# Regrouping GpSimd's scatters over the scan steps and moving eight embedding gathers into a scan, in a Mamba and mixture-of-experts layer

## The diff under test

The scatters of scans 2 to 6 no longer go one behind each of steps 0 to 7 but behind steps 0 (two), 3, 5, 11, 12 and 14 (two); those of the last scan behind steps 0 (two), 2 (three), 11, 12 and 13. Within a step the accumulating DMA is now issued ahead of the scatter. Of the 32 gathers, 24 are still issued at the start; the last eight, for chunks 6 and 7, go into scan 1 (which has no scatters) at the same places, with a semaphore of their own, for which ScalarE waits before it first reads these rows.

```diff
-SCATTERS = {n: n for n in range(2 * TPC)}
+SCATTERS = {0: (0, 1), 3: (2,), 5: (3,), 11: (4,), 12: (5,), 14: (6, 7)}
+LAST_SCATTERS = {0: (0, 1), 2: (2, 3, 4), 11: (5,), 12: (6,), 13: (7,)}
+GATHERED_LATE = 2 * TPC
...
-        gathered = [sem(f"gathered{k}") for k in range(4)]
+        gathered = [sem(f"gathered{k}") for k in range(5)]
...
+            def gather(g, landed):
+
+                nc.gpsimd.indirect_dma_start(
+                    h_all[:, g, :], None, emb, bass.IndirectOffsetOnAxis(ids_sb[:, g:g + 1].bitcast(U32), 0),
+                    bounds_check=VOCAB - 1, oob_is_err=False).then_inc(landed, 16)
...
-            for g in range(GT):
+            for g in range(GT - GATHERED_LATE):
...
-                nc.gpsimd.indirect_dma_start(
-                    h_all[:, g, :], None, emb, bass.IndirectOffsetOnAxis(ids_sb[:, g:g + 1].bitcast(U32), 0),
-                    bounds_check=VOCAB - 1, oob_is_err=False).then_inc(gathered[min(g // TPC, 3)], 16)
+                gather(g, gathered[min(g // TPC, 3)])
...
+                    if c + 1 < NCH and n in (9, 11, 12):
+                        add_term(c + 1, (9, 11, 12).index(n))
                     if c > 1:
-                        if n in SCATTERS:
-                            scatter(c - 2, SCATTERS[n])
-                    if c + 1 < NCH:
-                        if n in (9, 11, 12):
-                            add_term(c + 1, (9, 11, 12).index(n))
+                        for k in (LAST_SCATTERS if c == NCH - 1 else SCATTERS).get(n, ()):
+                            scatter(c - 2, k)
+                    if c == 1:
+                        for k in SCATTERS.get(n, ()):
+                            gather(GT - GATHERED_LATE + k, gathered[4])
...
                 if c == 3:
-                    act.wait_ge(gathered[3], 16 * (GT - 3 * TPC))
+                    act.wait_ge(gathered[3], 16 * (GT - GATHERED_LATE - 3 * TPC))
+                if c == NCH - 2:
+                    act.wait_ge(gathered[4], 16 * GATHERED_LATE)
```

## What the kernel has to compute

```python
h = W[x]                                            # x: (4, 1024) ids of 8000
# Mamba block, on _layernorm(h)
xin, res = split(layernorm(xn, ln_w, ln_b) @ in_proj_w.T)
xin = silu(causal_conv4(xin) + conv_b)
dt, Bm, Cm = split(xin @ x_proj_w.T)
delta = softplus(dt @ dt_proj_w.T + dt_proj_b)
# for each t:  h = exp(delta*A) * h + delta*B*u ;  y = sum_n h * C
h = h + ((y + u * Dv) * silu(res)) @ out_proj_w.T
# experts, on _layernorm(h)
probs = softmax(tokens @ router_w); topw, topi = top_k(probs, 2)
out = sum_e gates[:, e] * (silu(tokens @ w1[e]) @ w2[e])
h = h + residual + out
```

## Baseline

| | before |
|---|---|
| median of 3 runs | 1161.13 us (1160.9 to 1162.07) |
| the profiled execution's own time | 1164.07 us |
| its span | 1162.3 us |
| TensorE busy | 1042.7 us (90%) |
| VectorE busy | 843.7 us (73%) |
| GpSimd busy | 733.4 us (63%) |
| ScalarE busy | 691.8 us (60%) |
| 126 products `hc` on GpSimd (line 628) | 433.1 us, 3437 ns each |
| 128 products `dbu` on VectorE (line 1611) | 249.6 us, 1950 ns each |
| 64 scatters (line 603) | 122.1 us, 1908 ns each |
| GpSimd idle ahead of `hc`, ended by `dbu` | 175.1 us |

### One profiled run, no edit

How to read it: one execution, slowest core, us unless ns; L and a number is a source line. 1 busy time by engine, 2 the same in 40 slices (tenths; PEclk the granted TensorE clock), 3 DMA queues, 4 the chain that set the end, 5 groups by cost and what they waited for, 6 DMA issues and landing times.

```text
span 1162.3 us, 14167 instructions
## 1 busy us (share of the span) xinstructions
PE 1042.7 (90%) x4364; PEld 613.3 (53%) x4364; DVE 843.7 (73%) x1112; ACT 691.8 (60%) x1347; POOL 733.4 (63%) x335
## 2 busy tenths in 40 slices
PE   9978899999989889898988985867999999999995
PEld 3332353444435335344333532423798898899885
DVE  7879999999999999999999999999341111111111
ACT  2767679758758767866864874554553444444440
POOL 5877656679759758858975976786334433333333
PEclk9989999999899999999999997888999999999998
DMA  2323532723723453372373345266178888778862
GB/s 56 92 91 99 166 106 86 197 83 98 183 91 126 116 150 110 97 192 83 112 176 93 125 126 158 88 182 166 47 188 200 197 208 190 193 191 208 199 165 24
DMA packets 103052, 158.58 MB, mean 136 GB/s; under 512 B 11218, under 2 KB 82338, under 8 KB 102976
## 3 DMA queue, kind: packets, MB, share of 16 engines
q1 hardware_dynamic: 84976, 127.58, 37.6%
q0 software_dynamic: 18000, 30.08, 13.9%
HBM read 126.03 MB, written 18.21 MB: 124 GB/s over the span
## 4 chain that ended last, share of the span: by engine, by line
PE 29%; POOL 28%; issue 25%; DVE 12%; DMA 2%; ACT 1%; SPq 1%; POOLq 0%; DVEq 0%
POOL hc L628 21%; PE hp L1327 12%; PE yp L1347 7%; POOL lists L603 6%; DVE hst L1594 6%; PE work L1347 5%; DVE dbu L1611 4%; PE tr L1305 2%; PE decay_ps L1075 1%; DMA delta<-du 1%; POOL delta L583 1%; DMA c_bc<-c_scratch 0%; DMA delta<-sp_one 0%; SPq L432 0%; PE work L1179 0%
## 5 line engine op out<-in xcount | busy, mean ns | idle before, releaser
L628 POOL TENSOR_TENSOR hc<-hst,c_bc 128x1536 f32<-128x1536 f32 x126 | 433.1, 3437 | 177.9 <-DVE dbu L1611 175.1
L1200 PE MATMUL y_ps<-hc,ident 128*128 128x512 f32 x756 | 389.1, 655 | 86.8 <-POOL hc L628 86.5
L913 ACT ACTIVATE decay_ps<-delta,a_neg 128x512 f32<-128x512 f32 x384 | 260.1, 688 | 214.0 <-DVE hst L1594 212.8
L1200 PEld LDWEIGHTS y_ps<-hc,ident 128*128 128x128 f32 x756 | 147.0, 205 | 290.0 <-issue 166.0
L1611 DVE TENSOR_TENSOR dbu<-du,b_bc 128x1536 f32<-128x1536 f32 x128 | 249.6, 1950 | 1.6 <-DVE du L1472 1.2
L1594 DVE TENSOR_TENSOR_SCAN hst<-decay_ps,h_last,dbu 128x512 f32<-128x512 f32 x192 | 232.7, 1267 | 3.1 <-ACT decay_ps L913 0.7
L656 POOL DMA_INDIRECT out<-ys,token x72 | 111.8, 1553 | 194.9 <-DMA out<-ys,token 88.2
L1594 DVE TENSOR_TENSOR_SCAN hst<-decay_ps,dbu 128x512 f32<-128x512 f32 x192 | 220.9, 1206 | 8.8 <-issue 5.7
L1032 ACT ACTIVATE xp<-tr,affine 64x256 f32<-64x256 f32 (+3 forms) x160 | 77.4, 535 | 137.2 <-PE tr L1305 136.6
L1327 PE MATMUL hp<-xp,w_sb 64*128 64x256 f32 (+1 forms) x1440 | 151.2, 361 | 0.0
L603 POOL DMA_INDIRECT lists<-row,slot x64 | 122.1, 1908 | 21.9 <-issue 12.2
(11 more groups left out here) (232 smaller groups left out, 997.5 us busy)
## 6 DMA issues: line engine op xcount, KB each, us to landing
b_bc<-b_scratch SPq DMA_DIRECT2D x64, 512.0 KB, 4.4
c_bc<-c_scratch SPq DMA_DIRECT2D x64, 512.0 KB, 5.4
w_sb<-w SPq DMA_DIRECT2D x40, 576.0 KB, 5.6
w_sb<-w SPq DMA_DIRECT2D x40, 288.0 KB, 4.2
w_sb<-w SPq DMA_DIRECT2D x40, 192.0 KB, 4.0
xt<-lists SPq DMA_DIRECT2D x32, 197.0 KB, 4.8
delta<-du POOLq DMA_DIRECT2D x7, 768.0 KB, 6.8
delta<-sp_one POOLq DMA_DIRECT2D x7, 768.0 KB, 6.0
```

Of the source, the lines that this page charges most:

```text
L628: nc.gpsimd.tensor_tensor(hc[:, n % HS, :, :], hst[:, n % 2, :, :], c_bc[:, (n // CG) % 2, n % CG:n % CG + 1, :].broadcast_to([P, MT, CH]) ...
L913: nc.scalar.activation(decay_ps[:, m, :], delta[:, s, m, :], ACT.Exp, scale=a_neg[:, m, n:n + 1]).then_inc(decay_ready, 1)
L1200: mm = nc.tensor.matmul(y_ps[:, m, :], ident[:, :], hc[:, n % HS, m, :], start=False, stop=(n == N - 1))
```

## A guess before measuring

The prediction took VectorE's scans to bind the edited stretch, with hc and dbu taking turns and scatters waiting for dbu. Its terms, 6 + 1.5 + 1 - 3.2 = 5.3 us less, gave 1155.8 us, range 1151.5 to 1161.

## Measured

The edit saved 1.6% of the run time.

The changed kernel takes 1143.74 us (median; 1142.4 to 1144.18) where the kernel before takes 1161.6 us in the same comparison: ratio 0.9842, 95% interval 0.9825 to 0.9859, so 17.9 us less, more than three times the gain that was forecast. The prediction had the direction; its range (1151.5 to 1161) did not hold the time.

The account below looks back on a forecast made before the run.

Parts of the forecast that it names:

- scans 2 to 6, scatters moved: Scatter cost falls from about 5.2 us a scan to 3.9, a gain of 1.3, some 6 us in five scans.
- the last scan, scatters moved: In the last scan, the scatters' new places gain about 1.5 us.
- the start, eight gathers fewer: At the kernel's start, the last gather began as c_bc landed, so hc starts only its 1.01 us sooner.
- scan 1, eight gathers more: In scan 1, the eight added gathers cost about as much as scatters, 3.2 us.
- what a scatter does that has begun first: Beside side work: two scatters outlast the gate; one begun there and outlasting it still pays, 0.87 us at step 0.
- the second scatter of step 0: Behind step 0, after the change: it pays 0.87 us, since two scatters outlast the gate.
- the one of step 11: At step 11 the accumulating DMA's issue goes first and uses up the side work's room: it pays 0.7 us.
- one of the pair of step 14: At step 14, one of the two scatters pays 0.7 us.
- the scatters' cost before the change: In each of scans 2 to 6, seven of eight scatters pay: about 5.2 us, part hidden under ScalarE's silu work.
- Step 12: At step 12 the accumulating DMA's issue goes first and uses up the side work's room: the scatter pays 0.8 us.
- Step 3: The scatter of step 3 falls into the silu gap (GpSimd idle 2.51 us) and pays about 0.1 us.
- Step 5: The scatter of step 5 pays 0.7 us after the change.

## Review

### Why the prediction was wrong, and where it was right

The change regroups the scatters of a scan beside VectorE's side work and takes eight gathers out of the start. In each of a scan's 16 steps VectorE ends with the product dbu for the next step, and GpSimd then multiplies the scanned values by C (hc) and issues what DMAs it has; both products read two inputs from SBUF. The forecast was a gain of 5.3 us; measured were 17.9.

| | forecast, us | by the traces, us |
|---|---|---|
| scans 2 to 6, scatters moved | -6 | -14.7 |
| the last scan, scatters moved | -1.5 | -2.5 |
| the start, eight gathers fewer | -1 | -5.5 |
| scan 1, eight gathers more | +3.2 | +0.8 |

The last column adds up to 21.9. Behind the scans the changed kernel took 1.7 us more, and the profiled execution of the kernel before was 2.5 us above its median, which leads to the 17.9 of the medians.

**Main cause of the gain: most moved scatters became free, since they now begin ahead of dbu.** Of the 56 scatters and moved gathers in the changed kernel's scans, 16 were still held, where 41 of the 48 scatters had been before. A scatter (an indirect DMA's issue on GpSimd) that begins while VectorE runs dbu is held until dbu ends and takes some 0.9 us more behind it; hc and the next dbu follow late, and a step takes 5.98 us instead of 5.14 in the even scans and 5.31 in the odd ones. One that begins ahead of dbu, by as little as 0.07 us, takes 0.97 us and holds nobody: scans 2 to 6 together last 14.7 us less than before, the last scan 2.5. The proof is a kernel that left every scatter where it was and only added a 0.39 us reduction on VectorE ahead of dbu: with 35 operations more, it was 15.5 us faster than the kernel before (ratio 0.9866, interval 0.9834 to 0.9897), and its scans 2 to 6 lasted 14.5 us less, as the reduction let the scatter begin first. With the scatters' places changed and the gathers left at the start, the kernel had the ratio 0.9866 too.

**The step that failed: what a scatter does that has begun first.** The prediction saw that a scatter beside dbu costs 0.87 us and that one beside the gate is free, and concluded that it needs its whole length of side work beside it; so it charged the second scatter of step 0, the one of step 11 and one of the pair of step 14 with 0.7 to 0.87 us each. All three cost nothing. In even scans the stretch behind step 0 takes 6.81 us with two scatters as it did with one; in scan 1, where gathers were added and nothing was there before, the stretch behind step 11 takes 6.79 us against 6.81 and that behind step 14 9.04 against 9.04. The scatters in the old trace did not tell the two readings apart: there each free one ended before dbu began, and none had begun just ahead of one. Two gathers of the opening gave a hint: the one of 57.03 us, 1.01 us long, ran 0.10 us into the dbu of 57.94, which showed 1.73 us all the same.

**A second size that was off, the other way.** The prediction took the scatters' cost before the change as 5.2 us in each scan. In the odd scans it was less: scan 3, with eight scatters, lasted 97.18 us, and scan 1, with none, 93.19, so 4.0 us. So there was less to win there than the prediction had it, and the free scatters gave more than the total shows.

**What was right.** The cost of a scatter that does lose the race, in the even scans (0.87 us forecast; a step with one took 5.98 us and a plain one 5.14; in the odd scans the plain one took 5.31, so that it cost 0.67). Step 12, where the accumulating DMA's issue goes first and puts the scatter 0.84 us behind dbu: 0.8 us forecast; in scan 1, with a gather there, the stretch grew by 0.89 and the next shrank by 0.14. Step 3, whose delay falls into ScalarE's silu work: 0.1 us forecast; in scan 1 the two stretches behind steps 3 and 4 take 11.33 us against 11.27. Step 5 was forecast at 0.7 everywhere; it is paid in the even scans (in scan 4 the scatter begins 0.12 us behind dbu and the stretch takes 6.11 us) and in scan 5 (6.35 us). It is not paid in scans 1 and 3, where the gather begins 0.16 us and the scatter 0.14 us ahead, and the stretch takes 5.57 and 5.56 us against 5.54 in scan 1 before. So a scan gained 2.6 to 3.3 us, not 1.3.

**The gathers in scan 1** were charged with 3.2 us. They obey the same rule and cost 0.83 (scan 1 lasted 94.02 us against 93.19).

**The start.** The prediction took the first hc to be bound by the load of c_bc, the values of C that it reads, because a row put the end of a gap ahead of the last gather down to that load, and gave it 1 us. That row is of a gather, which does not wait for c_bc: the page names there what happened to end last, and the load seen was the second group's, issued at 55.0 us, while the first had been issued at 36.8. With eight gathers fewer, the first hc began 7.1 us sooner, at the second dbu's end. Of that, 5.5 us were left at the start of scan 1, since before the change the first two hc ran back to back and caught up. With only the gathers moved and the scatters left as they were, the ratio was 0.9968 (0.9944 to 0.9992), some 4 us less.

**Not settled.** Some held DMAs break the simple form of the rule. In scan 5 of the changed kernel a scatter began 0.12 us ahead of dbu, beside three small operations of VectorE, and was held for 2.74 us. With only the scatters moved the same scatter was held for 2.73 us (0.12 us ahead), and with only the gathers moved the gather of that place in scan 1 for 2.78 us (0.13 us ahead); yet others at that place, 0.12 to 0.17 us ahead, were free.
The Trainium skill, "SBUF — State Buffer", section "Who interferes with whom", states that a VectorE instruction with two SBUF inputs contends with a GpSimd instruction that reads SBUF, and that issue order, not the shape of the operation, decides who blocks. The traces agree: 2.32 us against 0.97 for scatters of the same size, begun 0.29 us behind and 0.07 us ahead of dbu. For VectorE's two-port modes the same section of the Trainium skill has whoever issues first keep the shared ports for its whole instruction. In these traces, with a product of two SBUF inputs, a scatter begun second did wait for dbu's end, but dbu took 1.75 us beside a scatter that had begun first, so here a scatter does not keep VectorE out for its whole length.

### What to carry to other kernels

Where two engines shut each other out, compare the starts, not only the durations: a stretched row and its neighbour's start tell who lost the race and by how much. If a short operation loses it by a few tenths of a microsecond in every step, moving it behind side work that is just longer than that margin, or even adding such work, can be worth more than any saving in it: here an added operation of 0.39 us brought steps of 5.98 us down to 5.48. And a releaser named ahead of an instruction that can't be waiting for it is a coincidence in time; look for the instruction's own wait before it goes into a sum.

### What the hardware showed that was not expected

- An indirect DMA's issue on GpSimd that begins ahead of a two-input VectorE product costs that product nothing, though they overlap for 0.9 us (scatter 427.12 for 0.97, dbu 427.19 for 1.75). GpSimd's own product hc, begun first, does hold VectorE: in the last scan of the changed kernel a side operation on two SBUF inputs, 0.23 us elsewhere, began 0.01 us behind the last hc of GpSimd, which is in three parts (784.15 for 3.72), and showed 3.80 us:

```profile
784.16 3.80 DVE L1560 TENSOR_TENSOR placed<-pick,place 128x64 f32<-128x64 f32 x1
```

- The opening runs at one of two TensorE clocks. Busy times by stretch, the granted clock third from the end, of the kernel before and then of the kernel with the scatters' places alone:

```profile
17.00:24.00 7.00, 6.37 (x12) 1.77 (x12) 4.86 (x12) 1.23 (x4) 2.99 (x3) 1.00 0.07 15
24.00:36.00 12.00, 11.07 (x28) 4.63 (x28) 9.93 (x40) 7.39 (x11) 6.36 (x6) 1.00 0.07 13
```

```profile
17.00:24.00 7.00, 6.48 (x7) 1.79 (x8) 3.24 (x9) 0.60 (x1) 2.99 (x3) 0.55 0.07 15
24.00:36.00 12.00, 11.26 (x15) 3.59 (x14) 8.74 (x31) 2.41 (x4) 4.17 (x4) 0.55 0.02 3
```

In the second the clock stood near its lower level (0.55, where 1.00 is 2.4 GHz) from 17 to 36 us. From 1 to 16 us TensorE had been busy for 13.44 us there, and for 14.88 in the kernel before; why the clock fell is not shown. The first dbu began at 55.40 us instead of 47.64. The code up to there is the same in both. It matters for the gathers: at the lower clock the row of gathers ends only 0.9 us behind the second dbu (62.29 us; first hc at 63.20), so that moving eight of them would, by estimate, bring the first hc forward by only that, not by the 7.1 us of the other opening. The kernel with the small reduction had the lower clock there too (0.54), and was still 15.5 us faster than the kernel before.
